# Slot weights from 128 VectorE multiply-adds, counting matmuls between the expert steps

### Which function is being tuned?

```python
h = (x_flat @ W_gat).reshape(M, HEADS, NUM_EXPERTS)
a_src = (h * att_src).sum(-1)
a_dst = (h * att_dst).sum(-1)
e = leaky_relu(a_src[src] + a_dst[dst], 0.2)
ee = exp(e - segment_max(e, dst)[dst])
alpha = ee / (segment_sum(ee, dst)[dst] + 1e-16)
agg = segment_sum(h[src] * alpha[:, :, None], dst) + b_gat
scores = layernorm(agg).reshape(M, HEADS, NUM_EXPERTS).mean(1)
w = softmax(top_k(scores, 2))
out = sum over experts of g[..., None] * (gelu(x @ W1[ei] + b1[ei]) @ W2[ei] + b2[ei])
```

### What does the change do?

The per-head products on ScalarE and the four long sums on VectorE are gone. VectorE now forms `dslot` with 4 multiplications and 124 dependent multiply-adds over 176 slots, the four heads in turn, and does so before the work on the clamped edges. On TensorE, batch k - 11 of the counting matmuls stands at the end of expert step k, for k = 11 to 15; the last transposition, `turn_back(15)`, stands behind the fifth batch. The matmul that asks whether more gathers are needed stands in step 11, no longer in step 8. On VectorE all five one-hot batches stand before `scan_part(0)`, which stood between the fourth and the fifth. The ScalarE program is otherwise as it was: after the expert steps come `copy_yt(15)`, `copy_y(14)`, `copy_y(15)`, and then the exponentials of the three parts.

```diff
--- before.py
+++ after.py
@@ -63,11 +63,11 @@
 FIRST_K = 64
 
 PAIRS_F = EXPERTS * 4
-WEIGH_FROM, WEIGH_EACH = 5, 12
 PARTS = (0, 112, 152, SLOTS)
 SOMETIMES = (160, 168)
 OUT_PARTS = (0, 11, 21, NC)
-SCAN_BEFORE = 4
+COUNT_FROM = PAIRS_F - OHB
+KNOW_MORE_AT = COUNT_FROM
 
 EARLY_W, LATE_W = 3 * E + E + 10 * E + 4 * E + 4 + NC + 4 * E, 7 * HF + EXPERTS * (HIDDEN + E + 2)
 XT, CT = NC, NC * NC // P
@@ -135,7 +135,6 @@
     ppc = a1(C, P)
     squares_a = a1(GT * E)
     seg = carve(stage_a, BF16)(NC, SLOTS)
-    segd = carve(stage_a[:, NC * SLOTS // 2:])(2, NC, SLOTS)
     onehot = carve(stage_a, BF16)(2, 2, 64, OHC)
     a4 = carve(stage_a, I32)
     gen_dst, gen_src = a4(EC), a4(EC)
@@ -313,7 +312,7 @@
     keys_ready, keys_counted, feats_ready, feats_stored, feats_in, shown, keys_taken = (
         sem(n) for n in ("keys_ready", "keys_counted", "feats_ready", "feats_stored", "feats_in", "shown",
                          "keys_taken"))
-    seg_ready, weighted, dslot_done = sem("seg_ready"), sem("weighted"), sem("dslot_done")
+    seg_ready, dslot_done = sem("seg_ready"), sem("dslot_done")
     more_ready, more_summed, more_known, gathered_more, last_gathered = (
         sem(n) for n in ("more_ready", "more_summed", "more_known", "gathered_more", "last_gathered"))
     clamped_parts = sem("clamped_parts")
@@ -713,16 +712,6 @@
             act.wait_ge(y_turned, k + 1)
             a_.activation(yexp[:, e, 8 * b:8 * b + 8, :], v3(bank[3][:, :], E), ACT.Copy).then_inc(y_copied, 1)
 
-        def weigh(h, j):
-
-            if j == 0:
-                act.wait_ge(seg_ready, 1)
-                if h >= 2:
-                    act.wait_ge(dslot_done, h - 1)
-            ins = a_.activation(segd[:, h % 2, j, :], seg[:, j, :], ACT.Copy, scale=rows[:, j, HF + HEADS + h:HF + HEADS + h + 1])
-            if j == NC - 1:
-                ins.then_inc(weighted, 1)
-
         def exponentials(n):
 
             a, b = PARTS[n], PARTS[n + 1]
@@ -736,14 +725,9 @@
                 copy_yt(k - 1)
             if k >= 2:
                 copy_y(k - 2)
-            for n in range((k - WEIGH_FROM) * WEIGH_EACH, (k - WEIGH_FROM + 1) * WEIGH_EACH):
-                if 0 <= n < HEADS * NC:
-                    weigh(n // NC, n % NC)
         copy_yt(PAIRS_F - 1)
         copy_y(PAIRS_F - 2)
         copy_y(PAIRS_F - 1)
-        for n in range((PAIRS_F - WEIGH_FROM) * WEIGH_EACH, HEADS * NC):
-            weigh(n // NC, n % NC)
         for n in range(len(PARTS) - 1):
             exponentials(n)
 
@@ -956,14 +940,14 @@
             expert_out(k)
             if k >= 1:
                 turn_back(k - 1)
-            if k == PAIRS_F // 2:
+            if k == KNOW_MORE_AT:
                 pe.wait_ge(more_ready, 1)
                 pe.wait_ge(keys_taken, SHOWS)
                 p_.matmul(bank[5][:, 0:len(SOMETIMES)], ones_col[:, :], more[:, :], start=True, stop=True) \
                     .then_inc(more_summed, 1)
+            if k >= COUNT_FROM:
+                histogram(k - COUNT_FROM)
         turn_back(PAIRS_F - 1)
-        for b in range(OHB):
-            histogram(b)
         pe.wait_ge(hist_copied, 1)
         p_.matmul(per_key_ps, same_pair[:, :], histo[:, :], start=True, stop=True).then_inc(hist_summed, 1)
         pe.wait_ge(missing_ready, 1)
@@ -1414,6 +1398,15 @@
         v.tensor_scalar(head[:, :], head[:, :], -1.0, 1.0, ALU.mult, ALU.add).then_inc(vec, t.up())
 
 
+        for j in range(NC):
+            for h in range(HEADS):
+                a_dst = rows[:, j, HF + HEADS + h:HF + HEADS + h + 1]
+                if j == 0:
+                    v.tensor_scalar(dslot[:, h], seg[:, j, :], a_dst, None, ALU.mult).then_inc(dslot_done, 1)
+                else:
+                    dve.wait_ge(dslot_done, HEADS * (j - 1) + h + 1)
+                    v.scalar_tensor_tensor(dslot[:, h], seg[:, j, :], a_dst, dslot[:, h], ALU.mult, ALU.add) \
+                        .then_inc(dslot_done, 1)
         clamped_rest()
         v.tensor_scalar(cidx, ccand, -1.0, None, ALU.add).then_inc(vec, t.up())
         settle()
@@ -1424,12 +1417,7 @@
             settle()
         for digit, place in zip((hi16, lo16), digit_ps):
             v.tensor_copy(place, digit.bitcast(F32)).then_inc(vec, t.up())
-        dve.wait_ge(more_summed, 1)
-        v.tensor_scalar(more_i[:, :], bank[5][:, 0:len(SOMETIMES)], 0.5, None, ALU.is_gt).then_inc(more_known, 1)
-        for h in range(HEADS):
-            dve.wait_ge(weighted, h + 1)
-            v.tensor_reduce(dslot[:, h], segd[:, h % 2].rearrange("p j l -> p l j"), AX.X, ALU.add).then_inc(dslot_done, 1)
-        dve.wait_ge(dslot_done, HEADS)
+        dve.wait_ge(dslot_done, HEADS * NC)
         settle()
         dve.wait_ge(counting_ready, 1)
 
@@ -1487,9 +1475,10 @@
 
 
         for b in range(OHB):
-            if b == SCAN_BEFORE:
-                scan_part(0)
             onehots(b)
+        dve.wait_ge(more_summed, 1)
+        v.tensor_scalar(more_i[:, :], bank[5][:, 0:len(SOMETIMES)], 0.5, None, ALU.is_gt).then_inc(more_known, 1)
+        scan_part(0)
         dve.wait_ge(hist_used, OHB)
         v.tensor_scalar(histo[:, :], pair_ps[:, 0:P:2], odd[:, 0:1], None, ALU.mult).then_inc(vec, t.up())
         settle()
```

### What did one profiled run look like?

One profiled execution on the slowest core, in us unless ns is written; L12 is line 12 of the kernel. 1 busy time (PEld: TensorE's weight loads), 2 busy tenths in 40 slices (PEclk: granted clock), 3 DMA queues, 4 the chain that ended last, 5 costly groups with the idle time before them and its releaser, 6 DMA issues.

```text
span 531.1 us, 3809 instructions
## 1 busy us (share of the span) xinstructions
PE 257.3 (48%) x1133; PEld 153.2 (29%) x1133; DVE 386.4 (73%) x674; ACT 157.2 (30%) x317; POOL 278.6 (52%) x272
## 2 busy tenths in 40 slices
PE   0011346799968449754743650899998400000000
PEld 0010223577834107211211210677766300000000
DVE  6999998037787999999999549764891382004997
ACT  2632326644211011639957990000000000001100
POOL 7437435980010000277777777776877725772091
PEclk9999999989976755695775765555555555555555
DMA  8960001000000000011101011110147211110002
GB/s 334 220 109 1 0 38 39 1 1 1 1 1 0 1 0 1 32 11 10 11 10 11 9 11 10 11 10 10 8 110 12 11 41 29 10 10 4 0 0 79
DMA packets 26709, 16.05 MB, mean 30 GB/s; under 512 B 22016, under 2 KB 25088, under 8 KB 26176
## 3 DMA queue, kind: packets, MB, share of 16 engines
q1 hardware_dynamic: 20464, 12.98, 9.3%
q0 software_dynamic: 6224, 2.83, 7.4%
HBM read 11.68 MB, written 4.11 MB: 30 GB/s over the span
## 4 chain that ended last, share of the span: by engine, by line
POOL 35%; DVE 13%; issue 12%; DMA 2%; POOLq 0%; DVEq 0%; ACT 0%; ACTq 0%
POOL stage_c L522 29%; POOL stage_c L538 5%; DVE xin L1729 2%; DVE stage_b L1725 2%; DVE cand L1198 1%; DVE recv L1195 1%; DVE stage_c L1483 1%; DMA stage_c<-node_rows,senti 1%; DMA node_rows<-rows 0%; DVE xn L1303 0%; DMA stage_c<-slot_rows,taili 0%; DVE cand L1353 0%; DVE stage_a L1670 0%; DMA slot_rows<-stage_c 0%; DVE rows L1359 0%
## 5 line engine op out<-in xcount | busy, mean ns | idle before, releaser
L522 POOL DMA_INDIRECT stage_c<-node_rows,senti x160 | 157.7, 986 | 119.6 <-DMA node_rows<-rows 69.5
L947 PE MATMUL bank<-stage_a 128*128 128x128 bf16 x320 | 81.1, 435 | 18.4 <-DVE stage_a L1442 18.4
L947 PEld LDWEIGHTS bank<-stage_a 128*128 128x128 bf16 x320 | 56.5, 177 | 42.9 <-DVE stage_a L1442 19.3
L1442 DVE TENSOR_TENSOR stage_a<-bank,bdc 128x8192 bf16<-128x8192 bf16 x10 | 43.7, 4421 | 15.2 <-PE bank L947 15.1
L1322 DVE MAX8 stage_c<-bank 128x8 f32<-128x248 f32 x128 | 44.7, 407 | 7.5 <-PE bank L882 7.2
L722 ACT ACTIVATE stage_a<-stage_a,rows 128x176 f32<-128x176 bf16 x128 | 44.1, 458 | 18.7 <-DVE dslot L1431 9.9
L1431 DVE TENSOR_REDUCE dslot<-stage_a 128x176 f32<-128x5632 f32 x4 | 38.5, 9635 | 13.2 <-ACT stage_a L722 13.2
L922 PE MATMUL bank<-xnT,late_w 64*128 64x512 f32 x64 | 25.6, 888 | 40.3 <-ACT hid L702 22.0
L538 POOL DMA_INDIRECT stage_c<-slot_rows,taili x32 | 30.2, 943 | 21.7 <-DMA slot_rows<-stage_c 12.2
L882 PE MATMUL bank<-stage_c,owner_w 128*128 128x248 bf16 x128 | 27.6, 320 | 18.3 <-DVE stage_c L1322 17.9
L731 ACT ACTIVATE stage_c<-stage_c 128x448 f32<-128x448 f32 (+2 forms) x6 | 2.1, 397 | 113.5 <-DVE stage_c L1472 113.5
(11 more groups left out here) (320 smaller groups left out, 613.3 us busy)
## 6 DMA issues: line engine op xcount, KB each, us to landing
stage_a<-in_protein_pair SPq DMA_DIRECT2D x8, 512.0 KB, 7.6
stage_c<-node_rows,senti POOLq DMA_INDIRECT x160, 2.4
stage_c<-in_edge_index SPq DMA_DIRECT2D x2, 1024.0 KB, 6.5
slot_rows<-stage_c SPq DMA_DIRECT2D x1, 1344.0 KB, 4.8
xin<-in_x SPq DMA_DIRECT2D x1, 1024.0 KB, 10.1
early_w<-in_early SPq DMA_DIRECT2D x1, 722.0 KB, 11.6
out<-xin SPq DMA_DIRECT2D x2, 352.0 KB, 2.5
stage_c<-slot_rows,taili POOLq DMA_INDIRECT x32, 2.4
```

The lines of the kernel that those rows point to most:

```text
L522: g.indirect_dma_start(out=gath[:, l, :], out_offset=None, in_=node_rows[:, :], in_offset=bass.IndirectOffsetOnAxis(ap=locali[:, 2, l:l + ...
L947: mm = p_.matmul(pair_ps, high[:, :, c], low[:, :, c], start=(b == 0 and c == 0), stop=(b == OHB - 1 and c == PAIRS - 1))
L1442: ins = v.tensor_tensor(onehot[:, b % 2, h].rearrange("p k (a c) -> p k a c", c=REP), every_k.to_broadcast([P, 64, OHC // REP, REP]), coun ...
```

### How fast was the old version?

| what | us |
|---|---|
| median of three runs | 533.46 |
| the profiled execution, its own time | 532.86 |
| its span in the trace | 531.1 |
| busy: VectorE, GpSimd, TensorE, ScalarE | 386.4, 278.6, 257.3, 157.2 |
| 160 gathers (line 522), first start to last start | 221.62 to 428.50 |
| gathers in most of that stretch, start to start | 1.25 |
| one batch of one-hots (line 1442, two instructions), example | 391.50, 8.76 long |
| expert double step on TensorE, example at half clock | 286.57 to 291.60 |
| scan of the last part starts | 431.79 |
| the 32 last gathers (line 538), first start to last start | 441.67 to 480.35 |
| the copy of an expert's output (line 714), example | 0.62 |

### Did it help?

Run time went up by 6.9%.

The changed kernel takes 572.86 us, the median of 10 runs (568.96 to 576.38), against 535.65 us for the kernel before (532.15 to 539.17, 10 runs): a ratio of 1.0685, 95% interval 1.064 to 1.073. It is 37 us slower, far above the range. The profiled execution took 573.13 us, its span is 571.3 us.

A forecast was written before the change was run, and what follows sets the result against it. VectorE's scans, held by late exponentials until 416 + 3, bound it: then 9.5, 2.8, 9.5 and 7.5 us, ending at 448.5 instead of 439.3. All behind moves 9 us to 542.5; less 1 to 2 for clock, 541 us, range 534 to 549.

The forecast's parts named there:

- the range: Predicted time of the whole changed kernel: 534 to 549 us, around 541 us.
- a few us: GpSimd's gathers: fused multiply-adds may slow them, but a few us there hide under VectorE's later scans.
- The term that was right in kind: ScalarE's late exponentials stop the scan of part 0 until 416 + 3; VectorE ends at 448.5, all behind moves 9 us.
- 29.3 by the terms: VectorE after the exponentials: 9.5 us rest of part 0's scan, 2.8 counts, 9.5 part 1, 7.5 part 2.
- One multiply-add every 0.26 us: VectorE: overlapped fused instructions over 160 elements take about 0.26 us, so 128 take about 35 us; counting starts at 317.
- 3 us were taken: ScalarE: from counting's end near 416 to the end of part 0's exponentials, 3 us.
- 448.5: End of VectorE's last scan in us, against 439.3 before.
- 1 to 2 us were taken off: Counting on TensorE: dense expert steps may raise its clock and shorten each batch, 1 to 2 us off the total.
- the prediction's way to a faster end: Counting mostly at full clock ends before 407; gathers set the end again, at about 533 us; no separate chance given.
- counting ends near 416, as before: TensorE: counting starts at 317; five batches of 16.2 us and four expert steps give 81 + 18, ending near 416.

The follow-up runs named there:

- the weights alone: Changed kernel with only the 128 multiply-adds, both inputs in SBUF; counting batches and scan of part 0 placed as before: 569.54 us (4 runs), ratio 1.0609.

### Why was the prediction wrong?

**The main cause.** 124 multiply-adds, each with both tensor inputs in SBUF, follow one another on VectorE for 38.8 us without a gap. In the changed kernel one indirect DMA of GpSimd took 39.47 us under them, instead of 0.94. The 160 gathers of the kernel set its end, and nothing catches those 38.5 us up: VectorE waited 28.33 us for part 1, and the kernel took 572.9 us instead of 535.7. With the multiply-adds' sums in PSUM, so that one input is in SBUF, each gather beside them took 0.94 us again and the kernel 549.0 us. With only their output in PSUM it took 573.2 us and the gather 39.47; with only the second input there, 545.9 us (these two leave out the accumulation). With the multiply-adds alone, and the counting as before, the kernel took 569.5 us. So the first half of the change carries almost all of the loss, and the second SBUF input, not the write, is what does it.

The Trainium skill has a rule for this, in "SBUF — State Buffer", section "Who interferes with whom": a VectorE instruction with two SBUF inputs contends with a GpSimd instruction that reads SBUF. The closing table of that page, "Summary: rules for kernel authors", adds that whoever issues second fully blocks until the first is done. The runs here agree about the second input. They differ in length: the blocked gather waited not for one instruction of 0.39 us but for a row of them. The section on who interferes also infers, for `tensor_tensor`, that such inputs don't hold up the making of DMA descriptors; an indirect DMA was held up here by multiply-adds for 38.5 us, and by a `tensor_tensor` of 2.04 us too (below), and the measurement decides. Whether it is the making of descriptors that waits, or the reading of the gather's indices from SBUF (`senti`), no run parts.

**The step that failed.** The prediction named the effect and gave it no price from the profile: fused multiply-adds "may also slow the gathers, but a few us there hide under the later scans". The size was wrong, and with it the overlap. A few us would have hidden: with the sums in PSUM GpSimd was done with part 1 at 417.5, and VectorE, late for the exponentials, took it up at 437.8. But it was 38.5 us, more than that slack, so the gathers set the end again. The kernel before showed the effect in its own timeline:

```profile
381.59 0.95 POOL L522 DMA_INDIRECT stage_c<-node_rows,senti  x1 [0.30 <-issue]
382.84 2.53 POOL L522 DMA_INDIRECT stage_c<-node_rows,senti  x1 [0.30 <-issue]
385.68 1.22 POOL L522 DMA_INDIRECT stage_c<-node_rows,senti  x1 [0.31 <-issue]
387.20 1.08 POOL L522 DMA_INDIRECT stage_c<-node_rows,senti  x1 [0.30 <-issue]
388.59 2.72 POOL L522 DMA_INDIRECT stage_c<-node_rows,senti  x1 [0.30 <-issue]
...
382.52 2.04 DVE L1477 TENSOR_TENSOR stage_c<-stage_c 128x1792 f32<-128x1792 f32 x1
384.59 6.87 DVE L1483 TENSOR_TENSOR_SCAN stage_c<-stage_c 128x112 f32<-128x112 f32 x20
```

A gather that meets a 2.04 us instruction with two SBUF inputs takes 2.53 us; under the row of 20 scans, which have two as well, three gathers took 1.22, 1.08 and 2.72. Under the four sums of 9.6 us each, which have one input, gathers stayed at 0.94. Two readings were open from this: part of each gather is lost, which "a few us" fits, or GpSimd can stand for as long as a row of such instructions goes on without a gap. Under the second, a row of 124 instructions that only wait for a result four instructions back has no gap at all, and that should have been a rival with a price of nearly the length of the row. For the multiply-adds the second is what happened: with a short gap after every four of them (0.12 us of delay each) the gathers took 1.07 us and the kernel 548.2 us.

It is no general rule. The scans above leave no gap in the record either, and gathers got through; in the changed kernel four gathers began under the same 20 scans (424.34 to 431.17) and took 1.07 to 1.21 us. So a gap was enough in these runs, but not always needed. What let gathers in between two scans and kept one out over 116 multiply-adds is open. So the profile before gave a reason for the rival, not its price for certain.

**The term that was right in kind.** The exponentials of part 0 do come late, because on ScalarE they stand behind the copy of the last expert output, whose transposition stands behind the fifth counting batch. In the changed kernel this is hidden under the wait for the gathers. With the sums in PSUM it is what sets the end: VectorE's last scan ends at 454.8, not at 439.3, 15.6 us later, where the prediction had 9. From the end of the exponentials to there it took 29.1 us, as forecast (29.3 by the terms); the exponentials themselves ended at 425.7 and not at 419. With the transposition moved ahead of the fifth batch as well, the kernel took 538.3 us.

**Its sizes.** Two of them were low. One multiply-add every 0.26 us was taken from an instruction of 0.32 us on 160 elements; on 176 it was one every 0.313 us (38.83 us for 124), so counting started 5 us later than forecast, at 321.8 and not 317. From the end of counting to the end of the exponentials 3 us were taken; ScalarE also loaded its function table for 1.28 us, and with the sums in PSUM it was 4.0 us (421.7 to 425.7). The terms as written add up to 448.3, not 448.5, which changes nothing.

1 to 2 us were taken off for a higher clock of TensorE during the counting. The clock did rise in the changed kernel, but the batches did not get shorter; the expert steps between them did. The table by stretch of the changed kernel, for its first and third batch (the third column from the right is the granted clock):

```profile
322.00:338.00 16.00, 16.00 (x64) 10.98 (x63) 8.40 (x2) 0.00 (x0) 12.04 (x14) 0.50 0.09 10
...
362.00:378.00 16.00, 16.00 (x67) 11.23 (x65) 4.94 (x2) 0.94 (x2) 12.04 (x14) 0.69 0.11 10
```

The expert step between the second and the third batch, TensorE alone, in the changed kernel and then with the sums in PSUM:

```profile
358.10:362.10 4.00, 4.00 (x13) 0.61 0.11 10
...
360.90:365.60 4.70, 4.70 (x12) 0.50 0.10 10
```

The first batch stood wholly at the lower level (0.50, 1.2 GHz), the third partly at the higher (0.69 in the mean); they took 16.33 and 16.24 us. So these batches did not shorten with the clock, and the prediction's way to a faster end, counting mostly at the full clock and done before 407, has no support in the runs. The four expert steps took 14.6 us together in the changed kernel, at a mean clock of 0.50 to 0.65, and 16.9 with the sums in PSUM, nearly all at 0.50. So the clock gave back some 2 us, in another place than forecast.

**The forecast of "counting ends near 416, as before".** In the changed kernel it ended at 417.9. The start at 321.8 instead of 333.4 was spent on the four expert steps between the batches, as forecast. That it came out so near is in part luck: the start was 5 us late and the steps took 14.6 us, not 18. With the sums in PSUM the end was 421.7.

### What carries over to other kernels?

Before VectorE work with two SBUF inputs is put beside GpSimd's indirect DMAs, look in the timeline at what a gather takes under such instructions, and ask whether the new row of them has gaps. A row without gaps can cost its whole length, so give that a price of its own before calling it a few us. Two ways out were measured here: one operand in PSUM, or one instruction in four that waits for its predecessor. When a chain moves on one engine, follow each in-order queue behind it to the next reader: one transposition behind 16 us of matmuls held up two exponentials, a scan and the end.

### What was not expected of the hardware?

- A GpSimd instruction can be held up for 38.5 us by VectorE instructions of 0.39 us each. It was not served between any two of them until VectorE was idle for 0.04 us; in the kernel with a gap after every four, idle times of some 0.035 us were enough. Two gathers still got through in the first 2.5 us of the row (1.02 and 1.17 us), and others between scans without a gap (1.07 to 1.22 us); why these did is open.
- Multiply-adds with their sums in PSUM took 400 ns each, with both inputs in SBUF 389, and the row 38.32 against 38.83 us: moving the operand cost nothing but two copies of together 0.95 us.
- A counting batch of 64 matmuls took 16.2 to 16.4 us whether the mean granted clock was 0.50 or 0.69. What paces it was not tested.
- The landing of gathers can lag. Part 1's last gather landed 2.5 us after GpSimd was done with it before, and 6.5 us after it in the changed kernel, where the store of part 0 had been issued at 431, 24 us ahead of that gather. The stretch (columns as in the first table by stretch) shows a DMA share of 0.86 at 11 GB/s:

```profile
440.00:450.00 10.00, 0.00 (x0) 0.00 (x0) 0.00 (x0) 0.00 (x0) 7.56 (x9) 0.50 0.86 11
```

With the weights alone, where that store went out at 419, the share was 0.18 and the landing took 2.4 us. This would account for the 3 us between the two kernels (part 1 ready at 462.29 and 458.66). But in the kernel before, the share was 0.64 at 11 GB/s from 401 to 416, and part 1 still landed within 2.5 us. No run took the store away, so that it is the cause is only argued.
